# Local attention layers: scores and exponentials kept in PSUM until they are scaled

**Profile.** How to read it: one execution, slowest core, us unless ns; L and a number is a source line. 1 busy time by engine, 2 the same in 40 slices (tenths; PEclk the granted TensorE clock), 3 DMA queues, 4 the chain that set the end, 5 groups by cost and what they waited for, 6 DMA issues and landing times. The chain is left out here.

```text
span 5016.5 us, 122905 instructions
## 1 busy us (share of the span) xinstructions
PE 4480.6 (89%) x46344; PEld 3232.7 (64%) x46344; DVE 3639.1 (73%) x6997; ACT 3302.5 (66%) x6248; POOL 3573.0 (71%) x2862
## 2 busy tenths in 40 slices
PE   6677775679938999999999999999999999999996
PEld 4455554467716777677767777677776777677774
DVE  2688884466547777777777777787877777777774
ACT  2666552246616777777777777777777777777774
POOL 0566651121058898889888888889898989889892
PEclk8799997889969999999999999999999999999998
DMA  0000000033211111111111111111111111111111
GB/s 22 10 13 10 13 7 9 12 59 60 41 55 38 38 31 37 44 47 31 39 43 32 46 33 37 44 47 31 38 37 44 39 39 31 43 39 31 38 31 52
DMA packets 184909, 174.62 MB, mean 35 GB/s; under 512 B 127244, under 2 KB 167445, under 8 KB 173464
## 3 DMA queue, kind: packets, MB, share of 16 engines
q1 hardware_dynamic: 181272, 166.56, 14.0%
q10 hardware_dynamic: 3072, 0.40, 0.1%
HBM read 23.91 MB, written 4.22 MB: 6 GB/s over the span
## 5 line engine op out<-in xcount | busy, mean ns | idle before, releaser
L1737 PE MATMUL l_ps_w<-l_Wqkv,l_sT 128*128 128x512 f32 x2304 | 1205.5, 612 | 43.8 <-DVE l_t L2076 40.3
L2227 POOL TENSOR_TENSOR l_qk<-l_qk,l_t 128x512 f32<-128x512 f32 x768 | 972.9, 1272 | 346.7 <-DVE l_t L2076 346.5
L2238 POOL TENSOR_TENSOR l_rn<-l_n,l_half 128x16 f32<-128x16 f32 x384 | 1159.1, 3018 | 32.0
L2247 POOL TENSOR_TENSOR l_qk<-l_qk,l_rn 128x512 f32<-128x512 f32 x768 | 816.1, 1072 | 21.3
L1926 ACT ACTIVATE l_sq<-l_ps_w 128x512 f32<-128x512 f32 x768 | 460.7, 600 | 428.1 <-PE l_ps_w L1737 425.7
L2061 DVE TENSOR_REDUCE l_n<-l_sq 128x8 f32<-128x512 f32 x768 | 503.9, 677 | 22.2 <-ACT l_sq L1926 22.1
L2074 DVE TENSOR_TENSOR l_qk<-l_ps_w,l_ownq 128x512 f32<-128x512 f32 x384 | 263.5, 686 | 344.4 <-ACT l_sq L1926 343.5
L1747 PE MATMUL l_ps_t<-ident,l_qk 128*128 128x128 f32 x3072 | 478.2, 279 | 33.3 <-POOL l_qk L2247 16.2
L1737 PEld LDWEIGHTS l_ps_w<-l_Wqkv,l_sT 128*128 128x128 f32 x2304 | 380.2, 192 | 187.1 <-DVE l_t L2076 68.7
L1747 PEld LDWEIGHTS l_ps_t<-ident,l_qk 128*128 128x128 f32 x3072 | 344.9, 141 | 222.5 <-issue 117.8
L1763 PEld LDWEIGHTS l_ps_s<-l_kT,l_qz 128*64 128x64 f32 x12288 | 425.2, 139 | 29.7 <-issue 1.0
(11 more groups left out here) (289 smaller groups left out, 10182.3 us busy)
## 6 DMA issues: line engine op xcount, KB each, us to landing
l_Vs<-l_V SPq DMA_DIRECT2D x96, 768.0 KB, 5.3
l_Vs<-l_V SPq DMA_DIRECT2D x96, 128.0 KB, 5.3
l_Wqkv<-in_w_qkv_dram SPq DMA_DIRECT2D x12, 768.0 KB, 4.7
m_stack<-m_T SPq DMA_DIRECT2D x192, 32.0 KB, 1.9
a_qs<-a_qs SPq DMA_DIRECT2D x96, 64.0 KB
a_ks<-a_ks SPq DMA_DIRECT2D x32, 192.0 KB
l_xs<-X SPq DMA_DIRECT2D x96, 64.0 KB
l_xf<-X SPq DMA_DIRECT2D x96, 64.0 KB
```

Of the source, the lines that this page charges most:

```text
L1737: nc.tensor.matmul(ps_w[j % 2][:, :], sT[:, t * P:t * P + P], Wqkv[:, c * CH:c * CH + CH], start=True, stop=True).then_inc(qkv_made, 1)
L2227: nc.gpsimd.tensor_tensor(qk[:, 4 * t + c, :], qk[:, 4 * t + c, :], t2[c % 2][:, :], ALU.add).then_inc(roped, 1)
L2238: nc.gpsimd.tensor_tensor(rn[:, t, heads], n2[:, t, heads], half[:, :], ALU.pow).then_inc(powed, 1)
L2247: nc.gpsimd.tensor_tensor(v, v, rn[:, t, HC * c:HC * c + HC].unsqueeze(2).to_broadcast([P, HC, D]), ALU.mult).then_inc(scaled, 1)
```

**Starting point.**

- time, median of 3 runs: 5016.1 us (5014.97 to 5018.5)
- the profiled execution's own time: 5018.44 us
- its span: 5016.5 us
- PE busy (matmul): 4480.6 us, 89%
- DVE busy (VectorE): 3639.1 us, 73%
- ACT busy (ScalarE): 3302.5 us, 66%
- POOL busy (GpSimd): 3573.0 us, 71%
- mean granted clock of TensorE: 0.95

**Task.**

```python
def local_attention(q, k, v):                  # 16 heads of 64, windows of 32 tokens
    ...
    bk2, bv2 = (look(bk), look(bv))            # a window's keys: the window before and its own
    ...
    sim = jnp.einsum('bhwie,bhwje->bhwij', bq, bk2) * QK_SCALE
    sim = jnp.where(mask, -jnp.finfo(sim.dtype).max, sim)
    attn = jax.nn.softmax(sim, -1)
    out = jnp.einsum('bhwij,bhwje->bhwie', attn, bv2)
    return out.reshape(b, h, n, d)

def attn_layer(x, Wqkv, qs, ksc, Wo):
    qkv = x @ Wqkv
    ...                                        # q, k: l2 norm, scales, rotary
    out = local_attention(q, k, v)
    return out @ Wo
```

**Modification.** Lowering writes its result back to the score bank in PSUM, the exponentials are taken in place there, and the sums are read from there. The scaling by the inverse sums reads PSUM and writes `E` in SBUF. Two waits move with it: the scores of group g now wait for `norm_done` of group g-2, and the wait for the turned probabilities of group g-2 moves from the lowering to the scaling.

```diff
@@ scores(g), TensorE
-                        need(pe, lowered, GROUPS * n + g - 1)
+                        need(pe, norm_done, GROUPS * n + g - 1)
@@ expo(g), ScalarE
-                        nc.scalar.activation(E[g % 2][:, :], E[g % 2][:, :], ACT.Exp).then_inc(exp_done, 1)
+                        nc.scalar.activation(ps_s[g % 2][:, :], ps_s[g % 2][:, :], ACT.Exp).then_inc(exp_done, 1)
@@ lower(g), VectorE
                         dve.wait_ge(maxed, GROUPS * n + g + 1)
-                        need(dve, pt_turned, GROUPS * n + g - 1)
-                        nc.vector.tensor_tensor(E[g % 2][:, :].rearrange("p (h k) -> p h k", h=8),
+                        nc.vector.tensor_tensor(ps_s[g % 2][:, :].rearrange("p (h k) -> p h k", h=8),
                                                 ps_s[g % 2][:, :].rearrange("p (h k) -> p h k", h=8),
                                                 nmax[g % 2][:, :].unsqueeze(2).to_broadcast([P, 8, 2 * WIN]), ALU.add
                                                 ).then_inc(lowered, 1)
@@ sums(g), VectorE
-                        nc.vector.tensor_reduce(den[g % 2][:, :], E[g % 2][:, :].rearrange("p (h k) -> p h k", h=8),
+                        nc.vector.tensor_reduce(den[g % 2][:, :], ps_s[g % 2][:, :].rearrange("p (h k) -> p h k", h=8),
                                                 AX_X, ALU.add).then_inc(summed, 1)
@@ normalise(g), VectorE
                         dve.wait_ge(inverted, GROUPS * n + g + 1)
-                        probs = E[g % 2][:, :].rearrange("p (h k) -> p h k", h=8)
-                        nc.vector.tensor_tensor(probs, probs, den[g % 2][:, :].unsqueeze(2).to_broadcast([P, 8, 2 * WIN]),
+                        need(dve, pt_turned, GROUPS * n + g - 1)
+                        nc.vector.tensor_tensor(E[g % 2][:, :].rearrange("p (h k) -> p h k", h=8),
+                                                ps_s[g % 2][:, :].rearrange("p (h k) -> p h k", h=8), den[g % 2][:, :].unsqueeze(2).to_broadcast([P, 8, 2 * WIN]),
                                                 ALU.mult).then_inc(norm_done, 1)
```

**Outcome.** Slower: a run takes 8.3% more time than it did.

The changed kernel takes 5428.65 us (median; 5427.78 to 5434.78) against 5015.94 us for the kernel before: a ratio of 1.0825, 95% interval 1.0806 to 1.0843, or 413 us more. It is slower, as forecast, but the forecast was 5340 us and its range ended at 5400.

The account below looks back on a forecast made before the run. TensorE was taken to bound the kernel. Waits of 2.62 and 0.58 us plus restarts gave 3.4 us an item, over 96 items 326 us: 5016 + 326, about 5340 us, range 5265 to 5400.

Parts of the forecast that it names:

- What bounds the kernel: Where the change acts, TensorE sets the time, busy 981.60 of 1000 us; nothing on its path gets shorter.
- Which wait, and how long: TensorE waits for normalisations before the scores: 2.62 us for group 2, 0.58 us for group 0, 3.20 us an item.
- What the restart costs: TensorE restarting after each of two waits per item: some 0.1 us, an estimate, making 3.4 us an item.
- That only the lifetime matters, and not the memory: Other engines' work keeps its shapes, only operands change memory; what grows is a score buffer's life. No time counted for memory.
- The rival: Waits are absorbed because TensorE already stands behind later releases inside its busy time; ends at 5015 us; chance of same 0.02.

**Why the prediction was wrong.**

The main cause of the measured outcome: keeping a group's scores in their PSUM bank until they are scaled makes TensorE, the engine that sets the time, stand twice in each of the 96 items (a layer of one sequence) for a normalisation, and behind the longer stand it runs at half clock for some time in most items. With only the wait of the scores moved, from the lowering to the normalisation, and no data moved to PSUM, the kernel before took even longer, 5455 us. With 24 transposes that nothing uses keeping TensorE at work through the long stand, the changed kernel took 5314 us instead of 5429. The 413 us are thus about 300 us of holding back and about 114 us of lower clock.

**What bounds the kernel: right.** TensorE was busy 982 of 1000 us before; the time for which it is held back, 3.18 us an item, has gone into the program's time (about 300 us).

**Which wait, and how long: right.** The prediction laid TensorE's start of a group's scores beside the end of the normalisation that they would now need, and found 2.62 us for group 2 and 0.58 us for group 0, 3.20 in all. The changed kernel shows 2.67 and 0.51, 3.18 in all. It also argued that VectorE could not close the gap, because the normalisation stands behind the sums and rotation of a projection that TensorE starts only two projections ahead of those scores; in the trace the long wait is 2.67 us in 93 of the 96 items.

**What the restart costs: wrong, and this is the step that failed.** The prediction's sum had 0.1 us, an estimate with no row behind it, for restarting after each of the two waits, 0.2 us an item. Where the clock stays up an item takes 39.0 us against 35.72 before, 3.28 more, of which the waits are 3.18: about 0.1 us is left for both restarts. But 68 of 86 items took about 40.55 us, another 1.55 us, because TensorE's granted clock fell to the lower of its two levels behind the 2.67 us wait: four matmuls with the values took 0.48 us instead of 0.29. In the 3.9 us behind each of the short waits (0.51 us in nearly all items) the granted clock was 1.00. Over the program the term is worth about 114 us instead of the 19 that it was given, and that is why 5429 lies above the range.

The trace of the kernel before already showed such a price. At layer borders TensorE waited there for a rotation, and behind the wait it ran at half clock (timeline, then busy times and granted clock of the 4 us from that line on):

```profile
2007.18 3.74 PE L1806 MATMUL l_ps_o<-l_Wo,l_oT 128*128 128x128 f32 x32
2029.15 2.07 PE L1737 MATMUL l_ps_w<-l_Wqkv,l_sT 128*128 128x512 f32 x2 [6.38 <-DVE l_t L2076]
...
2029.10:2033.10 4.00, 3.95 (x28) 2.29 (x30) 3.21 (x8) 1.42 (x4) 2.57 (x2) 0.50 0.24 25
```

Two projection matmuls take 2.07 us where they usually take 1.02, at a clock of 0.50. The next output projection starts at 2052.08, so the item takes 44.90 us: 9.18 more than the usual 35.72, of which the wait itself is 6.38. The remaining 2.80 us lie behind the wait, and the 4 us at 0.50 are alone worth 2 by estimate. Nearer in length are two stands early in the local layers, where the first items still come in:

```profile
1520.08 1.12 PE L1747 MATMUL l_ps_t<-ident,l_qk 128*128 128x128 f32 x4 [2.43 <-POOL l_qk L2247]
...
1557.55 0.66 PE L1747 MATMUL l_ps_t<-ident,l_qk 128*128 128x128 f32 x4 [1.99 <-POOL l_qk L2247]
...
1520.08:1524.08 4.00, 4.00 (x30) 2.41 (x32) 0.00 (x0) 1.30 (x3) 2.22 (x2) 0.61 0.01 2
...
1557.55:1561.55 4.00, 4.00 (x45) 2.45 (x46) 3.58 (x7) 1.45 (x3) 3.38 (x3) 1.00 0.06 16
```

Behind the stand of 2.43 us the clock was 0.61 over 4 us in which TensorE worked throughout: by estimate 0.39 x 4 = 1.56 us lost, close to the 1.55 us by which the two kinds of items differ in the changed kernel. Behind the stand of 1.99 us it was 1.00. So the size of the term could be read for a wait of 2.67, though not how often it would be paid. In the Trainium skill, "TensorE: Matmul & The Clock Gate", section "What's actually happening", the array's clock is gated by how busy it has been lately, at 1.2 GHz when idle and 2.4 GHz when busy. This case's trace agrees: 0.50 behind the 6.38 us wait, 1.00 where TensorE had worked on.

**That only the lifetime matters, and not the memory: right in the main, off by some 27 us.** The prediction counted nothing for the operands' move to PSUM. With the wait alone and the data left in SBUF the kernel took 5455 us, 27 us more than with both. The mean of the scaling was 723 ns there and 687 ns in the changed kernel, where it reads PSUM. Ahead of the short wait the difference is larger (the scaling and the wait behind it with the wait alone moved, then the scaling and the wait in the changed kernel):

```profile
3736.05 0.83 DVE L2115 TENSOR_TENSOR l_E<-l_E,l_den 128x512 f32<-128x512 f32 x1
3737.03 0.41 PE L1757 MATMUL l_ps_s<-l_maskb,l_identb 128*64 128x512 bf16 x2 [0.65 <-DVE l_E L2115]
...
2212.02 0.69 DVE L2114 TENSOR_TENSOR l_E<-l_ps_s,l_den 128x512 f32<-128x512 f32 x1
2212.86 0.41 PE L1757 MATMUL l_ps_s<-l_maskb,l_identb 128*64 128x512 bf16 x2 [0.51 <-DVE l_E L2114]
```

The scaling is 0.14 us shorter, and so is the wait; the long wait is 2.67 instead of 2.69. Items are about 0.2 us shorter, by estimate 17 us over the 86. The rest goes with more items in which the clock stayed up (18 instead of 9, at 1.55 us each), and why they were more stays open. So does the question which of two equal waits lets the clock fall: the traces show both outcomes behind 2.67 us, and no run here varied the length. The items at full clock come at fairly even spacing, every fourth to seventh in the changed kernel and every eighth to eleventh with the wait alone moved.

**The rival, that the waits would vanish inside TensorE's recorded busy time and the kernel end at 5015 us:** nothing of it. TensorE stood 2.67 us before the scores of group 2, and everything behind them came later as well.

**What to carry to other kernels.**

When a change lets a buffer live longer, put the start of its next writer beside the end of its new last reader in the timeline of before: with a full engine in fixed order, the difference was lost in every round here (2.62 us read from the trace of before, 2.67 measured). If that engine is TensorE, price the time behind the wait too, from a place in the same trace where it stood about as long and came back. And judge a stand by what follows it: 24 useless transposes in the gap made this kernel 114 us faster, and moving the waiting step behind the three that follow it (5149 us) won back 279 of the 413, although one of the three then waited 0.52 us itself.

**What the runs showed that was not expected.**

- A stand of 2.67 us in an otherwise full TensorE lowered its clock in 68 of 86 items and cost 1.55 us there beyond its length; stands of 0.51 us did not. In the kernel before, one stand of 2.43 us lowered it (0.61 over the next 4 us) and one of 1.99 us did not.
- In the kernel before, the scaling with both operands in SBUF took 671 to 1528 ns (mean 725), and with only the wait moved its mean was 723. With the scores read from PSUM it took 680 to 693 ns (mean 687). Exponentials of 128 x 512 in place took 582 ns in PSUM and 631 ns in SBUF, while the sums hardly changed (684 ns from PSUM, 678 from SBUF).
